# Attention score products over 128 array rows instead of 72 and 73, with zeros behind the data

## What was changed

Both stacks become 128 partitions high. Partitions 64 to 127 of both are filled with zeros at the start (as f32, half as many elements); the loads then write partitions 0 to 71 as before. The negative maxima go to row 127 of `q_stack`, and a DMA writes ones, from a new tile, to row 127 of `k_stack`. The "max" products contract rows 0 to 126, the score products all 128. The semaphore of the maxima counts one transfer more.

```diff
-            q_stack = sb("q_stack", [KROWS + 1, H, S], BF16)
-            k_stack = sb("k_stack", [KROWS + 1, H, S], BF16)
+            q_stack = sb("q_stack", [P, H, S], BF16)
+            k_stack = sb("k_stack", [P, H, S], BF16)
+            ones = sb("ones", [P, P], BF16)
...
-                        sp.dma_start(q_stack[KROWS:KROWS + 1, g * HG:(g + 1) * HG, :].rearrange("o h t -> o (h t)"),
+                        sp.dma_start(q_stack[P - 1:P, g * HG:(g + 1) * HG, :].rearrange("o h t -> o (h t)"),
                                      neg_max[:]).then_inc(max_in, 16)
...
                         for g in range(NG):
                             load_stack(0, g)
+                        sp.wait_ge(setup_done, 2)
+                        sp.dma_start(k_stack[P - 1:P, :, :].rearrange("o h t -> o (h t)"), ones[:]).then_inc(max_in, 16)
...
-                    done(nc.gpsimd.memset(k_stack[64:KROWS + 1, :, :], 1.0))
+                    for stack in (q_stack, k_stack):
+                        done(nc.gpsimd.memset(stack[64:P, :, :].rearrange("p h t -> p (h t)").bitcast(F32), 0.0))
+                    done(nc.gpsimd.memset(ones[:], 1.0))
...
-                        q = q_stack[0:KROWS, hd, qt * P:(qt + 1) * P]
+                        q = q_stack[0:P - 1, hd, qt * P:(qt + 1) * P]
...
-                            nc.tensor.matmul(ps[:, k0:k1], q, k_stack[0:KROWS, hd, k0:k1], start=True, stop=k1 < w)
+                            nc.tensor.matmul(ps[:, k0:k1], q, k_stack[0:P - 1, hd, k0:k1], start=True, stop=k1 < w)
...
-                            pe.wait_ge(max_in, (NG * b + g + 1) * 16)
+                            pe.wait_ge(max_in, (NG * b + g + 2) * 16)
```

## The program it belongs to

```python
B, S, D, H = 4, 1024, 128, 16            # HD = D // H = 8
qvk = (h @ Wqvk).reshape(b, s, 3, H, HD)
q, v, k = (qvk[:, :, 0], qvk[:, :, 1], qvk[:, :, 2])
scores = jnp.einsum('bshi,bthi->bsth', q, k)
scores = scores + mask[None, :, :, None]          # causal
weights = jax.nn.softmax(scores / math.sqrt(d), axis=2)
wv = jnp.einsum('bsth,bthi->bshi', weights, v).reshape(b, s, d)
return wv @ Wo
```

## Where the time went without the edit

| what | before |
|---|---|
| median of 3 executions | 2250.2 us (2246.31 to 2284.75) |
| profiled execution | 2255.42 us, span 2253.7 us |
| TensorE busy in the span | 1782.2 us (79%) |
| VectorE busy | 1499.0 us (67%) |
| ScalarE busy | 834.9 us (37%) |
| GpSimd busy | 448.4 us (20%) |
| mean granted TensorE clock | 0.863 |

### One profiled run, no edit

One profiled execution on the slowest core, in us unless ns is written; L12 is line 12 of the kernel. 1 busy time (PEld: TensorE's weight loads), 2 busy tenths in 40 slices (PEclk: granted clock), 3 DMA queues, 4 the chain that ended last, 5 costly groups with the idle time before them and its releaser, 6 DMA issues. The chain is left out here.

```text
span 2253.7 us, 29112 instructions
## 1 busy us (share of the span) xinstructions
PE 1782.2 (79%) x11589; PEld 1156.7 (51%) x11589; DVE 1499.0 (67%) x2323; ACT 834.9 (37%) x1410; POOL 448.4 (20%) x250
## 2 busy tenths in 40 slices
PE   2788988888788887466349988898888888889777
PEld 1233333343333433255237777777777777777522
DVE  4667667666766662522278888888888888887332
ACT  0154543354445445100134443444444334443212
POOL 4000000000000000156223333333333333332000
PEclk9589977698879779665579999999999999999877
DMA  2515200220211000245200000000000000000000
GB/s 86 117 39 143 56 15 24 57 43 15 67 34 22 15 1 1 73 99 103 75 5 10 10 10 10 10 6 10 10 10 10 10 10 10 6 1 1 4 19 19
DMA packets 91587, 71.44 MB, mean 32 GB/s; under 512 B 26401, under 2 KB 84130, under 8 KB 89154
## 3 DMA queue, kind: packets, MB, share of 16 engines
q1 hardware_dynamic: 85314, 64.40, 10.8%
q0 software_dynamic: 6144, 5.25, 1.5%
HBM read 45.17 MB, written 24.30 MB: 31 GB/s over the span
## 5 line engine op out<-in xcount | busy, mean ns | idle before, releaser
L517 ACT ACTIVATE probs<-psS 128x512 f32<-128x512 f32 (+3 forms) x768 | 351.6, 492 | 415.4 <-PE psS L436 255.6
L557 DVE TENSOR_REDUCE row_max<-psD 128x1 f32<-128x128 f32 (+7 forms) x512 | 370.6, 754 | 185.4 <-PE psD L352 179.7
L1044 POOL TENSOR_TENSOR feat<-feat,den 128x2048 f32<-128x2048 f32 x64 | 231.8, 3622 | 645.1 <-DVE den L1330 645.1
L351 PE MATMUL psD<-k_stack,q_stack 72*128 72x512 bf16 (+3 forms) x768 | 250.9, 385 | 75.6 <-DVE row_max L557 50.4
L433 PE MATMUL psS<-q_stack,k_stack 73*128 73x512 bf16 (+3 forms) x768 | 273.3, 372 | 9.2 <-ACT probs L517 6.6
L1174 PE MATMUL psD<-v,atT 128*128 128x128 f32 x1024 | 193.9, 281 | 49.6 <-DVEq L1322 46.7
L794 POOL DMA_INDIRECT xs<-x_rows,slot_row x32 | 34.2, 1068 | 922.2 <-PEq L835 912.8
L448 PE MATMUL psO<-probs,v_aug 128*32 128x512 f32 (+3 forms) x1536 | 195.7, 587 | 0.0
L1174 PEld LDWEIGHTS psD<-v,atT 128*128 128x128 f32 x1024 | 154.6, 194 | 70.2 <-DVEq L1322 52.5
L1225 ACT ACTIVATE feat<-feat 128x2048 f32<-128x2048 f32 x64 | 122.5, 1913 | 147.2 <-DVEq L1323 146.8
L1177 PE MATMUL psD<-state,qfT 128*128 128x128 f32 x896 | 173.2, 275 | 0.0
(11 more groups left out here) (194 smaller groups left out, 2928.5 us busy)
## 6 DMA issues: line engine op xcount, KB each, us to landing
q_stack<-q_parts SPq DMA_DIRECT2D x48, 192.0 KB
k_stack<-k_parts SPq DMA_DIRECT2D x48, 192.0 KB
y_sums<-xe SPq DMA_DIRECT2D x16, 512.0 KB, 5.6
rows<-y_sums SPq DMA_DIRECT2D x128, 64.0 KB, 1.9
q_parts<-parts SPq DMA_DIRECT2D x4, 768.0 KB, 3.7
k_parts<-parts SPq DMA_DIRECT2D x4, 768.0 KB, 3.5
x_rows<-xe SPq DMA_DIRECT2D x4, 768.0 KB, 3.8
wg<-in_L_ffn_w_gate SPq DMA_DIRECT2D x16, 192.0 KB, 2.7
```

What stands on the lines that cost most here:

```text
L351: nc.tensor.matmul(ps[:, k0:k1], q, k_stack[0:KROWS, hd, k0:k1], start=True, stop=k1 < w)
L517: nc.scalar.activation(probs[:, n % 2, j, 0:w], psS[:, (S_.pos - 1) % 3, 0:w], ACT.Exp, scale=SCALE).then_inc(exp_done, 1)
L557: d_done(nc.vector.reduce_max(row_max[:, i:i + 1], ps[:, 0:(qt + 1) * P], AX))
L1044: nc.gpsimd.tensor_tensor(f, f, den[:, t % 2, s].unsqueeze(2).broadcast_to([P, 2 * H1, FD]), ALU.mult).then_inc(scaled, 1)
```

## Expected

TensorE was taken to set the pace in the attention stage, with VectorE second. From 2250 us, 60 us of clock gain came off and 1 us of added work went on: 2191 us, range 2150 to 2254 us.

## Measured

Change in run time: -2.8%.

The change made the kernel faster: 2193.97 us median (2192.48 to 2195.32) against 2250.23 us, a ratio of 0.9723 with a 95% interval of 0.9685 to 0.9762. The same kernel timed again beside the kernel before on another occasion gave 0.9721 (0.97 to 0.9741).

What follows compares the result with a forecast made beforehand.

Steps and rivals of the forecast that it cites:

- the clock does not go by busy time alone: TensorE, attention stage: the clock follows how much of the array works, not only how long; 0.50 from 120 to 130 us.
- the strongest doubt: Attention stage: zeros are no activity or the gate counts something else, so the clock stays: 2251 us; within 2% had 0.40.
- second part: Attention stage, clock not lifted: if the lows shift unluckily, the time is near 2265 us.
- rows cost nothing at a given clock: Score products, 251 and 273 us together: columns, and so the cost at a given clock, stay the same with filled rows.
- The size: All sixteen attention groups: at most about 109 us saved; a little over half counted, 60 us, as VectorE takes much back.
- the bound: Per attention group, busy time times one minus clock: 16 us for that at 388 us, 13 us at 92 us.
- Two readings of the kernel before: Attention groups: TensorE busy 40 to 50 of 45 to 63 us; 38 us at 1.00 against 59 us at 0.68.
- The limit by VectorE: Attention groups: VectorE takes much of the saving back, being busy 43.59 of the 59 us at 388 us.
- The added work: Setup: two fills, 14.2 us in place of 13.7 us, a fill of ones and a 32 KB transfer; under 1 us.

## Looking back

### Why the prediction was right

The forecast was 2191 us (2150 to 2254), faster with a chance of 0.56; the kernel took 2194 us.

**The main cause** is TensorE's clock in the attention stage. The products of scores contracted 72 and 73 of the array's 128 rows; filled with zeros to 127 and 128, they are the same in number, yet TensorE is granted more of the full clock, and the loop fell from 794 us at 0.84 to 732 us at 0.95. With every other part of the change kept and the rows alone put back to 72 and 73, the kernel took 2266.6 us, 1.0054 of before, and the loop ran at 0.82. Beside that kernel the rows bring 72 us, beside the kernel before 61 us (2256.0 against 2194.7 us on the later occasion).

**That the clock does not go by busy time alone** was the basis, and holds. Before, TensorE worked from 115 to 132 us without a gap and was granted 0.50, the 1.2 GHz level, all the while (window: length; busy time and instructions of TensorE, its weight loads, VectorE, ScalarE, GpSimd; granted clock, DMA share, GB/s):

```profile
115.00:132.00 17.00, 17.00 (x64) 5.42 (x63) 8.29 (x13) 6.55 (x11) 0.00 (x0) 0.50 0.00 0
```

The Trainium skill ("TensorE: Matmul & The Clock Gate", What's actually happening) says that the gate is set by how busy TensorE has recently been, 1.2 GHz when idle and 2.4 GHz after sustained work. For this stretch the trace disagrees; by that rule the rows would have changed nothing and the time had stayed at 2250 us.

The same 36 products of that stretch in three kernels (before; after; the rows put back to 72 and 73 and the rest of the change kept; products that overlap the bounds are counted with them):

```profile
119.60:129.80 10.20, 10.20 (x40) 3.73 (x36) 5.37 (x7) 4.59 (x8) 0.00 (x0) 0.50 0.00 0
```

```profile
113.47:119.35 5.88, 5.74 (x40) 2.28 (x37) 4.96 (x7) 3.63 (x7) 0.00 (x0) 1.00 0.00 0
```

```profile
119.70:126.13 6.43, 6.25 (x41) 2.58 (x37) 5.05 (x7) 3.70 (x7) 0.00 (x0) 0.89 0.00 0
```

The change takes them from 10.20 to 5.88 us. But with the rows put back they took 6.43 us at 0.89, so one stretch proves nothing by itself: at 72 and 73 rows the same products are sometimes granted the full clock. What follows the rows is the mean over the loop, 0.84 and 0.82 against 0.95.

**That zeros count** was the strongest doubt (zeros are no activity: 2251 us). It fell: the 55 rows that the change adds to the maxima's products are zeros in both operands, and with those products alone made taller, by 55 rows of zeros and the one of maxima, the kernel still took 48 us less than before. The doubt had a second part, up to 2265 us if the stretches at half clock shift unluckily; the kernel with the rows put back took 2266.6 us.

**That rows cost nothing at a given clock** holds: the shortest and the longest of the maxima's products take 217 and 634 ns with 72 rows and with 127. The Trainium skill ("TensorE: Matmul & The Clock Gate", Why this matters for your kernels) says the same of 32 rows against 128, and the trace agrees for these heights.

**The size.** If the clock became full everywhere, the loop's sixteen groups could save 109 us of TensorE time (busy time times one minus the clock); 60 us of it was counted, because VectorE would take the rest. The loop gave 62 us, but that fraction was a guess and the reason given for it was only part of the truth, so the closeness is partly luck. The clock did not become full: the same product over the groups after the change still comes to about 27 us. TensorE's busy time fell by 77 us, and the loop by 62 us, so waits took back about 15 us; TensorE's waits for VectorE's maxima grew from 50.4 to 63.9 us. The larger part of what was missing from 109 us is the clock that stayed below full, not VectorE. For the first group the bound was 13 us and it gave 10 us. For the group that began at 388 us the bound was 16 us and it gave 8 us: it now takes 51 us, of which VectorE is busy 43.15 and TensorE 39.12.

**Two readings of the kernel before** were off. Its groups were said to take 45 to 63 us with TensorE busy for 40 to 50; they take 37 to 63 us, with TensorE busy for 31 to 51. And the group that took 38 us at 1.00 was set beside the one ahead of it, 59 us at 0.68, as if the clock made the difference. It makes little of it: after the change the two take 37 and 51 us at 1.00 and 0.93, and VectorE is busy 25.43 us in the one and 43.15 us in the other.

**The limit by VectorE** is plainest in the stage with maxima alone, ahead of the loop: the clock rose from 0.50 to 0.68 and TensorE's busy time fell from 22.77 to 19.90 us, but 29 us became 28 us, with VectorE busy 23.4 us of them:

```profile
63.00:92.00 29.00, 22.77 (x81) 7.13 (x81) 23.90 (x33) 0.00 (x0) 0.00 (x0) 0.50 0.54 114
```

```profile
63.00:91.00 28.00, 19.90 (x81) 6.36 (x81) 23.39 (x33) 0.00 (x0) 0.00 (x0) 0.68 0.59 123
```

**The added work** was put at under 1 us and is 0.46 us. The transfer of ones is issued at 63.94 us, long before the first score product at 93.1 us.

**What the prediction left out** is that the answer saturates. It treated the two kinds of product as one. Full rows in the score products alone gave 53 us, in the maxima's products alone 48 us, in both 61 us. The clock itself saturates: 0.93, 0.92 and 0.95 of full over the loop, from 0.84.

**What is left of the low clock** stands behind waits. In the changed kernel, in the group that begins at 255 us, TensorE waits 2.62 us for VectorE's maxima, and the next products run at half the clock (timeline of TensorE after: start us, us, instruction, idle before it and what ended it):

```profile
276.70 0.54 PE L356 MATMUL psD<-k_stack,q_stack 127*128 127x512 bf16 x2
277.08 0.22 PE L357 MATMUL psD<-mask_qk,identB 128*128 128x128 bf16 x1
277.14 0.38 PE L438 MATMUL psS<-q_stack,k_stack 128*128 128x512 bf16 x1
...
281.62 0.29 PE L356 MATMUL psD<-k_stack,q_stack 127*128 127x128 bf16 x1 [2.62 <-DVE row_max L562]
281.70 0.31 PE L357 MATMUL psD<-mask_qk,identB 128*128 128x128 bf16 x1
281.80 0.63 PE L438 MATMUL psS<-q_stack,k_stack 128*128 128x512 bf16 x1
```

The same 512-column product takes 0.38 us ahead of the wait and 0.63 us behind it. After the change, from 97 us to the end of the loop, each of the 17 falls of the clock has an idle stretch of TensorE of 2.0 to 3.1 us shortly ahead of it, and the clock is back after at most 7 us. Not every such wait is followed by a fall: one of 2.23 us at 310.6 us is not. Before, it fell 30 times in the loop, also without such a wait (at 115 us the longest shortly ahead was 0.83 us), and stayed at 0.50 for up to 20 us. So in this trace taller products go with fewer falls and an earlier return. That waits cause the remaining falls was read from the trace and not tried.

### What to carry to other kernels

Where TensorE is busy and its granted clock is still at 0.50, look at how many rows its products contract: rows of zeros cost no TensorE time here and brought the clock from 0.84 to 0.95 of full over a loop of 794 us. Most of it came with the first rows or with half of the products (47 to 53 of 61 us here), so pad what is easiest to pad. The gain ends where the next engine is busy, here VectorE, and groups that already run at 1.00 gain nothing. All this is one kernel on one core; whether the 32 columns of the products with the values hold the clock down as well was not tried. Judge such a change by the mean clock of the whole stage and by a kernel that keeps all but the rows, not by one stretch: short stretches change their clock with small shifts in time.

### What the runs showed of the hardware that was not expected

- The answer of the clock to rows is steep at first: 95 and 96 rows in place of 72 and 73 brought 47 us (loop at 0.91), the next 32 rows another 15 us (0.95).
- One row more, which crosses into the last strip of 32 partitions, changed 0.9798 to 0.9788, inside the intervals.
- The kernel with the rows put back but the rest of the change kept was 0.5% slower than the kernel before, with low clocks in other groups of heads. Which groups run slow at 72 and 73 rows seems to hang on small shifts in time; this was not settled.
- With 72 and 73 rows TensorE can work for 17 us without a gap and be granted 0.50 throughout (115 to 132 us before the change).
